# A gated cross-attention and feed-forward layer: x1 quantised without its variance, five weight pieces per matrix, PSUM in two regions of three banks

**Trace summary.** How to read it: one execution, slowest core, us unless ns; L and a number is a source line. 1 busy time by engine, 2 the same in 40 slices (tenths; PEclk the granted TensorE clock), 3 DMA queues, 4 the chain that set the end, 5 groups by cost and what they waited for, 6 DMA issues and landing times.

```text
span 74.8 us, 979 instructions
## 1 busy us (share of the span) xinstructions
PE 60.4 (81%) x309; PEld 28.7 (38%) x313; DVE 59.4 (79%) x154; ACT 49.3 (66%) x69; POOL 20.5 (27%) x33
## 2 busy tenths in 40 slices
PE   3999952689999704684999879799999999979930
PEld 1333412453444202241336435255446454545400
DVE  1039899982199997999975999998999999997440
ACT  3326159406859699959926997999899993773000
POOL 5600062500609200840001900000699900000000
PEclk9999999555799999555557999999999999999998
DMA  0589999999999999950000000000000000003334
GB/s 14 108 247 405 398 388 412 406 424 424 403 421 406 398 390 387 388 185 14 0 0 0 4 0 0 0 0 0 0 9 0 0 0 0 0 0 140 148 133 140
DMA packets 5124, 12.70 MB, mean 170 GB/s; under 512 B 544, under 2 KB 800, under 8 KB 5120
## 3 DMA queue, kind: packets, MB, share of 16 engines
q1 hardware_dynamic: 4976, 12.65, 45.1%
q10 hardware_dynamic: 144, 0.00, 0.1%
HBM read 11.60 MB, written 1.05 MB: 169 GB/s over the span
## 4 chain that ended last, share of the span: by engine, by line
DVE 42%; PE 34%; ACT 9%; DMA 6%; issue 4%; DVEq 1%; SPq 1%
PE ring L856 11%; PE ring L886 10%; DMA xs<-x 6%; DVE xq L608 5%; DVE gated L716 4%; DVE stats L474 4%; PE ring L832 4%; ACT wgq L335 4%; DVE wuq L641 3%; DVE wuq L648 2%; PE bank_t L871 2%; ACT gated L380 2%; PE bank_o L886 2%; PE bank_o L814 2%; PE bank_t L796 2%
## 5 line engine op out<-in xcount | busy, mean ns | idle before, releaser
L895 PE MATMUL ring<-zeros 128*128 128x512 bf16 x50 | 14.8, 457 | 1.4 <-DVE zeros L476 1.2
L856 PE MATMUL ring<-wgq,x2t 128*128 128x459 bf16 (+1 forms) x48 | 12.4, 417 | 1.2 <-DVE wgq L648 1.0
L856 PE MATMUL ring<-wuq,x2t 128*128 128x459 bf16 (+1 forms) x48 | 10.0, 357 | 0.4 <-DVE wuq L648 0.4
L316 POOL TENSOR_SCALAR wdq<-wd,winv 128x1024 int16<-128x1024 f32 (+1 forms) x6 | 7.0, 1192 | 10.0 <-DVE winv L634 10.0
L895 PEld LDWEIGHTS ring<-zeros 128*128 128x128 bf16 x51 | 5.6, 116 | 8.7 <-issue 3.7
L474 DVE BATCH_NORM_STATS2 stats<-xs 128x6 f32<-128x512 f32 x8 | 5.3, 686 | 4.0 <-DMA xs<-x 4.0
L364 ACT ACTIVATE gated<-ring 128x459 f32<-128x459 f32 (+1 forms) x12 | 6.4, 551 | 2.8 <-PE ring L856 2.6
L856 PEld LDWEIGHTS ring<-wgq,x2t 128*128 128x128 bf16 x48 | 5.2, 114 | 7.6 <-issue 2.5
L886 PE MATMUL ring<-wdq,prod_t 128*128 128x512 bf16 x32 | 7.4, 379 | 0.4 <-ACT prod_t L389 0.4
L716 DVE TENSOR_TENSOR gated<-ring,gated 128x459 f32<-128x459 f32 (+1 forms) x12 | 7.4, 623 | 0.0
L856 PEld LDWEIGHTS ring<-wuq,x2t 128*128 128x128 bf16 x48 | 4.6, 97 | 5.1 <-issue 0.9
(11 more groups left out here) (106 smaller groups left out, 99.6 us busy)
## 6 DMA issues: line engine op xcount, KB each, us to landing
wg<-w_gate_t SPq DMA_DIRECT2D x4, 688.0 KB, 10.9
wu<-w_up_t SPq DMA_DIRECT2D x4, 688.0 KB, 15.7
ctx<-ctx SPq DMA_DIRECT2D x4, 512.0 KB, 7.2
wd<-w_down_t SPq DMA_DIRECT2D x2, 1024.0 KB, 22.3
xs<-x SPq DMA_DIRECT2D x4, 256.0 KB, 4.7
out<-xs SPq DMA_DIRECT2D x3, 256.0 KB, 2.0
wd<-w_down_t SPq DMA_DIRECT2D x1, 512.0 KB, 16.4
out<-xs SPq DMA_DIRECT2D x2, 128.0 KB, 1.8
```

Of the source, the lines that this page charges most:

```text
L316: last = g.tensor_scalar(dst[:, c:end, :], src[:, c:end, :], winv[:, n:n + 1], 0.0, ALU.mult, ALU.add)
L856: last = m.matmul(ring[turn % R][:, 0:hi - lo], x2t[:, c, t * P:(t + 1) * P], gu_q[n][:, c, lo:hi], start=(c == 0), stop=(c == C - 1))
L895: m.matmul(bank[:], zeros[:, 0:P], zeros[:], start=True, stop=True)
```

**Old kernel.**

- time, median of 3 runs: 74.74 us (74.63 to 75.31)
- span of the profiled execution: 74.8 us, 979 instructions
- PE busy: 60.4 us (81%)
- DVE busy: 59.4 us (79%)
- ACT busy: 49.3 us (66%)
- POOL busy: 20.5 us (27%)
- DMA: 12.70 MB, mean 170 GB/s
- PE zero matmuls, 128x128 by 128x512: 50, 14.8 us busy
- gate and up projections on PE: 96, 12.4 and 10.0 us busy
- down products into the ring banks: 32, 7.4 us busy

**Reference program.**

```python
# x (2,256,512), ctx (2,512,512), w_gate and w_up (1376,512), w_down (512,1376), all float32
def fake_quant(x, s, z):                  # s = 8/255, z = 128
    return (clip(round(x / s + z), 0, 255) - z) * s
def activation_quant(x):
    scale = 127.0 / clip(max(abs(x), axis=-1, keepdims=True), 1e-5, None)
    return clip(round(x * scale), -128, 127) / scale
def weight_quant(w):
    scale = 1.0 / clip(mean(abs(w)), 1e-5, None)
    return clip(round(w * scale), -1, 1) / scale
def bitlinear(x, w): return einsum('bsh,oh->bso', activation_quant(x), weight_quant(w))

x = x + tanh(g_xattn) * matmul(fake_quant(layernorm(x)), fake_quant(ctx))   # x1
y = layernorm(x)
gated = relu(bitlinear(y, w_gate)) ** 2 * bitlinear(y, w_up)
x = x + tanh(g_ffn) * bitlinear(gated, w_down)
```

**Patch.** The program is written anew; the arithmetic of the reference stays.

- Loads: x, context and weights are laid out in DRAM as they will lie in SBUF, in the order x0, x1, ctx, ctx, x2, x3, ctx, ctx, gate, up, down. Parameters travel with x0. Each weight matrix arrives in five pieces, the last one short.
- x1: `first_residual` also sums each row. `centre` makes 512 times the centred row with its sign turned, and its maximum alone gives the scale by which it is rounded to int16 (the standard deviation cancels there). Sums of squares, root and Newton steps come later and feed only the factors behind the products.
- Context and token terms: `rest` (one per batch) is added before the first residual, the token's own term later, on ACT or POOL.
- PSUM: two regions of three banks for gate and up results, with relu and product over a whole tile where the code says `tile_`, and two banks for transposes.
- Weights are rounded in halves on ACT and POOL and clipped on DVE. Products are rounded on POOL, but for one half on ACT and one on DVE.
- Zero matmuls: 22 at the start and 2, 10, 2, 7 and 17 in pauses, for 31, 12, 4 and 4 (the last group stands in front of the gate projection). The lists of all engines are reordered.
- Stores: three from SP's queue and two from ACT's, for five from SP's.

Core of the diff; lists of calls are cut at their later part.

```diff
+LAND_GU = (0, 1376, 2752, 4128, 5024, 5504)
+LAND_DOWN = (0, 1536, 3072, 4096, 5120, 5632)
...
-        ring = [psum(f"ring{i}", [P, 512], F32) for i in range(R)]
-        bank_t = [psum(f"bank_t{i}", [P, 1024], F16) for i in range(2)]
+        reg = [psum(f"reg{i}", [P, 3 * H], F32) for i in range(2)]
+        turn = [psum(f"turn{i}", [P, 2 * H], BF16) for i in range(2)]
...
+            for b in range(B):
+                for t in range(b * TB, (b + 1) * TB):
+                    load_x(t)
+                for i in range(2 * b, 2 * b + 2):
+                    load_ctx(i)
+            for n in range(3):
+                load_weight(n)
...
+            store(0)
+            store(1)
+            store(3)
             sp.wait_ge(out_done, 16 * len(out_part))
...
+            def centre(t):
+                pool.wait_ge(x1_ready, t + 1)
+                g.tensor_scalar(xc[:, t, :], xs(t), -float(H), x1_sum[:, t:t + 1], ALU.mult,
+                                ALU.add).then_inc(centred[t], 1)
...
+            def round_x1(t):
+                pool.wait_ge(scale2_ready, t + 1)
+                g.tensor_scalar(x2i[:, t, :], xc[:, t, :], scale2[:, t:t + 1], -1.0 / H, ALU.mult,
+                                ALU.mult).then_inc(x2_rounded[t], 1)
...
+            def round_half(n, j, h):
                 pool.wait_ge(winv_ready, n + 1)
+                g.tensor_scalar(half_piece((wgq, wuq)[n], j, h).bitcast(I16), half_piece((wg32, wu32)[n], j, h),
+                                winv[:, n:n + 1], 0.0, ALU.mult, ALU.add).then_inc(w_rounded[n][j], 1)
...
+            def factors():
+                var, root, rstd = ln(1, VAR, slice(0, T)), ln(1, ROOT, slice(0, T)), ln(1, NEG_2_RSTD, slice(0, T))
+                pool.wait_ge(winv_ready, 2)
+                link(g.tensor_scalar(w_gu[:], wmean[:, 0:1], wmean[:, 0:1], 1.0 / CLIP, ALU.mult, ALU.mult))
+                link(g.tensor_scalar(w_gu[:], w_gu[:], wmean[:, 1:2], 1.0, ALU.mult, ALU.mult))
+                pool.wait_ge(inv_root_ready, 1)
+                link(g.tensor_tensor(rstd, var, root, ALU.mult))
+                link(g.tensor_tensor(rstd, rstd, root, ALU.mult))
+                link(g.tensor_scalar(rstd, rstd, -0.5, 1.5, ALU.mult, ALU.add))
+                link(g.tensor_tensor(rstd, rstd, root, ALU.mult))
+                pool.wait_ge(scale2_ready, T)
+                link(g.tensor_tensor(isx[:], unit2[:], rstd, ALU.mult))
+                link(g.tensor_tensor(isx3[:], isx[:], isx[:], ALU.mult))
+                link(g.tensor_tensor(isx3[:], isx3[:], isx[:], ALU.mult))
+                g.tensor_scalar(gated_f[:], isx3[:], w_gu[:], 1.0, ALU.mult, ALU.mult).then_inc(factors_ready, 1)
...
+            round_x(0)
+            add_rest(1)
+            round_ctx(3)
+            round_x(2)
+            round_x(3)
+            add_rest(2)
+            add_rest(3)
+            centre(1)
+            round_x1(0)
+            centre(2)
+            round_half(0, 0, 0)
+            round_half(0, 0, 1)
+            round_half(0, 1, 1)
+            round_half(0, 1, 0)
+            round_x1(1)
+            round_x1(2)
+            round_half(1, 0, 0)
+            round_half(1, 1, 0)
+            round_half(1, 2, 1)
+            round_half(1, 2, 0)
+            factors()
+            round_x1(3)
+            square(1, 0)
+            square(1, 1)
+            square(2, 0)
+            round_product(0, 0)
+            round_product(0, 1)
+            round_down(3)
+            round_down(5)
+            round_down(0)
+            round_product(1, 1)
+            round_down(4)
+            down_factors()
+            round_product(2, 0)
+            round_product(2, 1)
+            add_token_rest(1)
...
+            store(2)
+            store(4)
...
+            def square_sum(t):
+                act.wait_ge(x1_ready, t + 1)
+                s.activation(gq16[:, t, 0:H].bitcast(BF16), xs(t), ACT.Square, bias=x1_sum[:, t:t + 1],
+                             scale=-float(H), accum_out=sq_sum[:, t:t + 1]).then_inc(sq_sums[t], 1)
...
             def first_residual(t):
                 dve.wait_ge(attn_ready, t + 1)
...
             def x1_amax(t):
...
+            def x1_scale(t):
+                dve.wait_ge(amax_ready, t + 1)
+                link(v.tensor_scalar(unit2[:, t:t + 1], amax[:, t:t + 1], AMAX_FLOOR * H, 1.0 / (LEVELS * H), ALU.max,
+                                     ALU.mult))
+                v.reciprocal(scale2[:, t:t + 1], unit2[:, t:t + 1]).then_inc(scale2_ready, 1)
...
+            def variance():
+                for t in range(T):
+                    dve.wait_ge(sq_sums[t], 1)
+                v.tensor_scalar(ln(1, VAR, slice(0, T)), sq_sum[:], 1.0 / H**3, LN_EPS, ALU.mult,
+                                ALU.add).then_inc(var2_ready, 1)
...
+            def tile_product(t):
+                dve.wait_ge(up_ready[t], G)
+                for done in square_ready[t]:
+                    dve.wait_ge(done, G // len(square_ready[t]))
+                v.tensor_tensor(gated[:, t, :], reg[side[1][t]][:, 0:I], gated[:, t, :], ALU.mult).then_inc(prod_ready[t], 1)
...
+            stats_of(0)
+            stats_of(1)
+            norm1(0)
+            norm1_scale(0)
             clip_ctx(0)
+            stats_of(2)
             clip_ctx(1)
+            stats_of(3)
+            keep_p1t(0)
+            norm1(1)
+            add_rest(0)
+            first_residual(0)
+            norm1_scale(1)
             clip_ctx(2)
             clip_ctx(3)
+            keep_p1t(1)
+            x1_amax(0)
+            rest_of(1)
+            keep_p1t(2)
+            keep_p1t(3)
+            first_residual(1)
+            x1_scale(0)
             first_residual(2)
+            sum_weights(0, 4)
+            x1_amax(1)
+            weight_scale(0)
+            x1_amax(2)
+            first_residual(3)
+            x1_scale(1)
+            sum_weights(1, 1)
+            x1_scale(2)
+            keep_x2t(0)
+            clip_group(0, 0)
+            clip_group(0, 1)
+            token_rest()
+            sum_weights(1, 4)
+            clip_group(0, 2)
+            weight_scale(1)
+            keep_x2t(1)
+            square_sum(1)
+            x1_amax(3)
+            variance()
+            keep_x2t(2)
+            sum_weights(2, 1)
+            x1_scale(3)
+            root_reciprocal()
+            clip_group(1, 0)
+            clip_group(1, 1)
+            clip_group(1, 2)
+            sum_weights(2, 2)
+            tile_product(0)
+            product_amax(0)
...
             sum_columns(0)
+            turn_x(0)
+            sum_columns(1)
+            keep_warm(2, bank(3))
             attend(0)
+            turn_x(1)
+            keep_warm(10, bank(3))
+            sum_columns(2)
+            sum_columns(3)
+            pe.wait_ge(p1t_ready, 1)
+            turn_x(2)
+            keep_warm(2, bank(3))
+            pe.wait_ge(p1t_ready, 2)
+            turn_x(3)
             attend(1)
             attend(2)
+            keep_warm(7, bank(3))
+            pe.wait_ge(p1t_ready, 3)
+            weight_total(0)
             attend(3)
+            pe.wait_ge(winv_ready, 1)
+            turn_x1(0)
+            pe.wait_ge(p1t_ready, 4)
+            sum_rows()
+            keep_warm(17, bank(4))
+            pe.wait_ge(x1_ready, 1)
+            project(0, 0, 0)
+            pe.wait_ge(rest_ready[0], 1)
+            project(0, 0, 1)
+            pe.wait_ge(x2t_ready[0], 1)
             weight_total(1)
+            pe.wait_ge(tok_rest_ready, 1)
+            turn_x1(1)
+            pe.wait_ge(x1_ready, 3)
+            project(0, 0, 2)
+            pe.wait_ge(x1_ready, 2)
+            project(0, 1, 0)
+            pe.wait_ge(rest_ready[1], 1)
+            project(0, 1, 1)
+            pe.wait_ge(winv_ready, 2)
+            turn_x1(2)
+            pe.wait_ge(x1_ready, 4)
+            project(0, 1, 2)
+            pe.wait_ge(relu_ready[0][0], 1)
+            project(0, 2, 0)
+            pe.wait_ge(relu_ready[0][0], 1)
+            project(0, 2, 1)
+            pe.wait_ge(relu_ready[0][0], 1)
+            project(0, 2, 2)
+            pe.wait_ge(relu_ready[1][0], 1)
+            project(1, 0, 0)
+            pe.wait_ge(relu_ready[1][0], 1)
+            project(1, 0, 1)
+            pe.wait_ge(relu_ready[1][0], 1)
+            project(1, 0, 2)
+            pe.wait_ge(relu_ready[2][0], 1)
+            project(1, 1, 0)
+            pe.wait_ge(relu_ready[2][1], 1)
```

More of the change, by code:

```diff
@@ L191, in gated_layer @@
-        up_ready = sem("up_ready")
-        prod_ready = sem("prod_ready")
+        var2_ready = sem("var2_ready")
+        root2_ready = sem("root2_ready")
+        inv_root_ready = sem("inv_root_ready")
+        factors_ready = sem("factors_ready")
+        f_down_ready = sem("f_down_ready")
+        floor_ready = sem("floor_ready")
+        c_out_ready = [sem(f"c_out_ready{t}") for t in range(T)]
+        gate_ready = [sem(f"gate{t}_ready") for t in range(T)]
```

(145 more changed lines are left out.)

1012 lines of the change are left out of this document (458 added, 554 removed).

**Effect.** Faster: a run takes 12.9% less time than it did.

| | before | after |
|---|---|---|
| time, median (lowest to highest) | 74.95 us (74.63 to 75.31), 4 runs | 65.26 us (64.85 to 65.63), 4 runs |
| ratio to before, 95% interval | | 0.871 (0.865 to 0.877) |
| span of the profiled execution | 74.8 us | 63.9 us, of a run that took 65.63 us |
| granted clock, mean | 0.883 | 0.992 |
| busy: PE, DVE, ACT, POOL | 60.4, 59.4, 49.3, 20.5 us | 54.5, 50.8, 48.2, 42.8 us |

The profile of before was taken of one of its longer executions: in the experiments' runs the kernel before had spans of 72.8 to 73.6 us at clocks of 0.907 to 0.953 when its time was 74.6 to 75.4 us, and spans of 75.1 to 75.5 us at 0.884 to 0.887 when it was 76.9 to 77.3 us, so the times fell by 9.7 us where the two profiles differ by 10.9 us. Time stands about 1.8 us above the span, in both kernels.

What follows compares the result with a forecast made beforehand. The prediction had the gate projection waiting for rounded gate weights and quantised x1, and PE bounding behind it. It summed 27 (start) + 35 (to last residual) + 3 (residual and store) + 1 (GpSimd) = 66.0 us, 62 to 71.5 in 8 of 10 cases.

Steps and rivals of the forecast that it cites:

- Start of the gate projection: First gate projection on PE: could start at 25 us, taken as 27 for pauses, against 35.11 before; 8 us saved.
- the x1 chain: Waits from x1 statistics at 22.14 us towards the gate projection; the change takes variance, root and Newton steps off this path.
- its sum for the start: Gate weights: last landing 20 us, total 21.5, scale, rounding and clip about 3; projection could start at 25, taken as 27.
- a total at 21.5 us: Gate weight total: needs only the last landing at 20 us plus a short sum on DVE; 29.06 us before.
- From the first projection to the last residual: Stretch behind the projection's start: 36.6 us before, taken as 35, as PE's useful work does not shrink much.
- Rounding left DVE and PE bounds the end: Behind the projection's start: rounding of products and weights leaves DVE, so PE should bound.
- After the last residual: End of the kernel: 3 us for residual and store, as before.
- The 1 us for POOL's slow passes: Added to the total: 1 us for GpSimd's slow passes, 1.19 us each.

**Why the prediction was right, and which of its steps was wrong.**

**The main cause: DVE's path from x1 to the first gate projection became shorter, mostly by the variance chain.** With that chain (statistics, aggregation, root, reciprocal and one Newton step of three operations) put back ahead of the x1 scales of the new kernel, it took 71.35 us, and 69.47 us with the second pair's part placed behind the gate clip, against 65.26 us without. The chain is worth 4.2 to 6.1 of the 9.7 us gained. It is an upper bound, as the later variance was left in beside it. With the chain back for both pairs the projection started at 32.65 us, close to the 33.37 us of the kernel before when zero matmuls were added to hold its clock at 2.4 GHz.

**Start of the gate projection: 27 us forecast, 26.41 us in the trace. The sum was right, its reason half wrong.** The prediction named the x1 chain as well, but its sum for the start goes by the gate weights alone: ACT's Abs sums, which end at 29 us before because other work stands between them, then a total at 21.5 us, rounding and clip; the x1 path has no term of its own in it. With zero matmuls added and those sums moved up to end at 21.5 us, the kernel before took 74.69 us, and 73.63 us with the zero matmuls alone. The projection started no sooner (34.47 and 33.37 us), for DVE's own list reached the weight scale only at 28.5 us; that edit also made two residuals wait 0.9 us in all. The gate total and the x1 path were about equally late, and the chain of waits showed the one that came last by 0.3 us. In the new kernel both go: the total is taken at 21.0 us and x1's scales need no variance. The landing was not the last input there: DVE summed the last gate piece at 20.23 us without waiting for it, right behind the third residual.

**The clock: smaller than the profile suggested.** The prediction had no term for it. The profiled execution of before runs at 1.2 GHz from 13 to 20 us and from 30 to 40 us. Holding the clock at 2.4 GHz in the kernel before gave 1.3 us; leaving the pause zeros out of the new kernel cost 1.55 us in time, and 2.85 us up to the last residual in the trace. In front of the projection the lists of DVE, ACT and POOL decide, and PE's slow matmuls mostly hide behind them: without the pause zeros the projection started only 0.7 us later. The kernel before had mean clocks of 0.907 to 0.953 in its usual runs and 0.883 in the profiled one. The Trainium skill, page "TensorE: Matmul & The Clock Gate", Part 1, says that one and the same kernel has a different number of half-rate matmuls at its start from run to run. The mean clocks vary from run to run here too, but at the start the profiled execution has 1.00 up to 12.6 us; its half clock comes later.

**From the first projection to the last residual: 35 us forecast, 33.0 us in the trace.** Rounding left DVE and PE bounds the end, as forecast: from 42.78 us the chain is PE's without a break. Up to there the engines are balanced rather than PE alone full: from 35 to 48.4 us PE is busy 13.04 of 13.4 us, DVE 12.74 and POOL 11.97, and the chain from 29.14 to 42.64 us is POOL's. Part of the difference from the 37.0 us before is the clock: with it held, the kernel before needed 35.7 us (33.37 to 69.05). Of the other 2.7 us most are pauses of PE: behind the start it waited 2.5 us for other engines in that run and 0.3 us in the new kernel.

**After the last residual: 3 us forecast, 4.5 us in the trace. This term was mis-sized.** The 3 us were counted from the first of two half-tile residuals; from the second, before had 2.7 us. The stores do crowd: all five are issued within 2.8 us here, at 57.2 to 60.0 us, where the kernel before spread them over 5.2 us (67.4 to 72.6), since the first residual waits 1.5 us for its factor from POOL. But that is not the reason. Without the pause zeros the same wait (1.49 us) and the same crowding (issues at 60.1 to 62.8 us) are there, the stores land 2.0 us after their issue as before, not 2.6, and the tail is 2.6 us; with the variance chain back, in either place, it is 2.6 us too. The two queues are not the reason either: from one queue the kernel takes 65.32 us, with a tail of 3.7 us. The two long tails are those of the two traces in which the DMA engines fetch a 16 KB packet of instructions among the last stores (from 58.98 and 59.55 us), and in which one store takes 1.15 and 0.98 us to issue instead of 0.33 to 0.43. So the likely cause is that fetch; no run moved it alone, and whether the executions without a profile have it is not known.

**The 1 us for POOL's slow passes** isn't found as a wait of PE: the longest wait of PE for POOL is 0.3 us, at the end of POOL's stretch of the chain. The prediction also took the span for the time, and time is about 1.8 us longer than the span. The misses cancel: 26.4 + 33.0 + 4.5 = 63.9 us of span, 65.63 us in that run, against 66.0 forecast. That the total came within 1 us of the measured 65.26 us is in part luck.

**Still open:** with the chain at 4.2 to 6.1 us and the clock at 1.3 us, 2.3 to 4.2 us are left. By stages, against the kernel before with the clock held, the start is 7.0 us earlier, the stretch to the last residual 2.7 us shorter and the tail 1.8 us longer. Of the 7.0 us, 1.2 are there before the chain could begin (second residual at 18.59 for 19.81 us), through the new order of loads and the first half; it wasn't tried alone either. For what is left the trace offers the weight and x1 rounding that left DVE (1.67 us for two tiles and 1.17 us for a third of the gate weights before), row sums made by the residual, and products over whole tiles. None was tried alone.

**What to carry to other kernels.**

A quantity that scales a whole row drops out where that row is quantised by its own maximum, and then only factors far behind need it: look for such chains of tiny operations on the engine that the first big matmuls wait for, as two pairs of them cost 4 to 6 us here. When the chain of waits names one late input, ask how late the others are before you move it: 5.7 us off one input brought nothing while a second was 0.3 us behind. Zero matmuls in pauses are worth what the matmuls behind them had on the critical path, 1.3 and 1.55 us of time here, however long the half-clock stretch looks. And before a long tail is explained, look at it in the traces of the other variants: here the same stores took 2.6 us in three of them and 4.5 us in the fourth.

**What the runs showed of the hardware that was not expected.**

Tiny DVE operations of some forms wait for a running POOL instruction. Of the kernel after, POOL's timeline, then DVE's:

```profile
13.40 1.19 POOL L330 TENSOR_SCALAR ctxq<-ctx,inv_s,neg_d 128x1024 int16<-128x1024 f32 x1
```
```profile
13.46 0.20 DVE L656 TENSOR_TENSOR ln<-ln 128x2 f32<-128x2 f32 x1
13.70 0.90 DVE L657 SCALAR_TENSOR_TENSOR ln<-ln 128x2 f32<-128x2 f32 x1
```

The two-column operation takes 900 ns, its twin of the first pair 164 ns, and it ends at 14.60 us, when POOL's rounding ends (14.59). The kernel before has the same at 10.34 us: 0.91 us for 128x4 elements, ending at 11.25 us beside a POOL rounding that ends at 11.24 us. The operation just ahead (L656) ran 0.20 us while POOL was at work, so not every one is caught. The Trainium skill, page "SBUF — State Buffer", section "SBUF: two separate sides", says that DVE operations in a two-port mode, or with two SBUF inputs against a GpSimd operation that reads SBUF, and GpSimd's operations hold a shared port pair in turn, each for a whole instruction; by that rule, such a wait ends with the other engine's instruction, as here. By the same rule L656, whose two inputs lie in SBUF, would have waited as well, and in the trace it did not. The wait cost DVE 0.7 us here, and about as much in the kernel before. POOL's addition of two 128x512 operands took 1442 ns in the mean (1270 ns before) and DVE's 0.69 us. The Trainium skill, page "GPSIMD Engine Reference", section 4.1, puts two-input operations at about twice DVE's time and one-input ones near line rate. The traces have 2.1 times for the first. For the second, rounding float32 to int16, POOL took 690 ns for 512 columns and mostly 1.12 us for 1024, where DVE took 1.17 us for 1836: 1.7 times DVE's time per column at 1024, with 0.8 ns for each further column.

A fetch of instructions can fall among a kernel's last stores, and nothing in its text shows it. In the kernel after, a 16 KB packet of instructions starts at 58.98 us, and the last store takes 1152 ns to issue and lands 3.5 us after it; in the traces without such a packet among the stores the issues take 0.33 to 0.42 us and the landings 1.7 to 2.1 us. All eight traces fit this, but that the one causes the other was not tested by itself.
